# Masks turned and term rows spread by DMA instead of TensorE in 24 of 32 graphs

**Profile.** One profiled execution on the slowest core, in us unless ns is written; L12 is line 12 of the kernel. 1 busy time (PEld: TensorE's weight loads), 2 busy tenths in 40 slices (PEclk: granted clock), 3 DMA queues, 4 the chain that ended last, 5 costly groups with the idle time before them and its releaser, 6 DMA issues.

```text
span 1265.9 us, 26610 instructions
## 1 busy us (share of the span) xinstructions
PE 1234.8 (98%) x8295; PEld 1022.5 (81%) x8295; DVE 996.0 (79%) x4024; ACT 1011.6 (80%) x2785; POOL 914.4 (72%) x1870
## 2 busy tenths in 40 slices
PE   7899999999999999999999999999999999999987
PEld 6677888888888888888888888888888887888775
DVE  3577788787888788888778888888888877888865
ACT  3798787888888888888888888888888887878852
POOL 6677777868778778777777877877877778676641
PEclk9999999999999999999999999999999999999999
DMA  6001111110111110111111011110001120100000
GB/s 212 1 26 35 35 43 43 43 28 17 43 43 43 43 35 18 34 43 43 43 43 24 20 43 43 43 43 26 10 35 43 35 67 10 34 27 19 17 26 34
DMA packets 43580, 47.84 MB, mean 38 GB/s; under 512 B 11184, under 2 KB 38960, under 8 KB 43440
## 3 DMA queue, kind: packets, MB, share of 16 engines
q1 hardware_dynamic: 43440, 46.15, 12.7%
HBM read 37.62 MB, written 8.52 MB: 36 GB/s over the span
## 4 chain that ended last, share of the span: by engine, by line
PE 82%; DVE 7%; ACT 5%; POOL 3%; issue 1%; DMA 1%; DVEq 0%; ACTq 0%; POOLq 0%
PE ps L565 13%; PE ps L577 12%; PE ps L630 8%; PE ps L695 8%; PE ps L686 8%; PE ps L586 7%; PE ps L672 7%; PE ps L643 5%; PE ps L659 4%; PE ps L622 4%; PE ps L608 4%; PE ps L571 2%; DVE z L862 2%; ACT z L797 2%; POOL z L494 1%
## 5 line engine op out<-in xcount | busy, mean ns | idle before, releaser
L494 POOL TENSOR_SCALAR z<-z,rec 128x256 f32<-128x256 f32 x768 | 360.4, 489 | 137.0 <-DVE rec L941 122.1
L797 ACT ACTIVATE z<-z,neg_max 128x256 f32<-128x256 f32 x512 | 253.3, 499 | 32.2 <-DVE neg_max L930 31.8
L565 PE MATMUL ps<-ident,z 128*128 128x128 f32 x1792 | 237.3, 274 | 3.6 <-POOL z L494 2.6
L565 PEld LDWEIGHTS ps<-ident,z 128*128 128x128 f32 x1792 | 205.1, 141 | 26.7 <-POOL z L494 4.3
L930 DVE CUSTOM_DVE_ANT_0 z<-ps,mask_n 128x256 f32<-128x256 f32 x512 | 185.4, 417 | 50.8 <-PE ps L643 46.4
L862 DVE CUSTOM_DVE_ANT_0 z<-pT,mask_t 128x256 f32<-128x256 f32 x256 | 147.3, 632 | 2.6 <-DMA pT<-passing 2.6
L784 ACT ACTIVATE pT<-ps 128x1024 f32<-128x1024 f32 x128 | 129.6, 1017 | 24.5 <-PE ps L659 12.6
L791 ACT ACTIVATE z<-z,neg_max 128x256 f32<-128x256 f32 x256 | 126.4, 498 | 0.7
L586 PE MATMUL ps<-val,pT 128*128 128x259 f32 x512 | 123.1, 384 | 2.9 <-ACT pT L809 2.9
L672 PE MATMUL ps<-w_sb,hT 128*128 128x260 f32 x512 | 123.1, 384 | 1.5 <-ACT hT L746 1.3
L695 PE MATMUL ps<-w_sb,pT 128*128 128x258 f32 x512 | 118.8, 385 | 3.0 <-DVE pT L975 2.8
(11 more groups left out here) (88 smaller groups left out, 2643.4 us busy)
## 6 DMA issues: line engine op xcount, KB each, us to landing
pT<-passing SPq DMA_DIRECT2D x32, 512.0 KB, 4.6
x_in<-in_x SPq DMA_DIRECT2D x32, 256.0 KB, 5.1
qkT<-in_adj SPq DMA_DIRECT2D x32, 256.0 KB, 2.7
out<-x_run SPq DMA_DIRECT2D x32, 256.0 KB, 4.2
w_sb<-in_L_gnn_W SPq DMA_DIRECT2D x3, 256.0 KB, 6.3
w_sb<-in_L_gnn_W SPq DMA_DIRECT2D x1, 512.0 KB, 8.0
passing<-cols SPq DMA_DIRECT2D x32, 4.0 KB, 2.1
pT<-in_L_gnn_a SPq DMA_DIRECT2D x2, 128.0 KB, 5.2
```

What stands on the lines that cost most here:

```text
L494: made = op.tensor_scalar(z[s][:, h % 4, t, :], z[s][:, h % 4, t, :], factor(h, t), 0.0, ALU.mult, ALU.add)
L565: done = tr(halves(b)[:, m, t * P:(t + 1) * P], z[s][:, h % 4, t, m * P:(m + 1) * P], ident[:])
L797: made = fn(z[s][:, h % 4, t, :], z[s][:, h % 4, t, :], ACT.Exp, scale=-1.0, bias=neg_max1[s][:, h, t:t + 1], accum_out=sum1[s][:, h, t:t ...
```

**Timings so far.**

- time, median of 3 runs: 1269.85 us (1267.71 to 1269.88)
- profiled execution: own time: 1267.8 us
- profiled execution: span: 1265.9 us
- TensorE matmuls busy: 1234.8 us (98%)
- ScalarE busy: 1011.6 us (80%)
- VectorE busy: 996.0 us (79%)
- GpSimd busy: 914.4 us (72%)
- chain of waits, share of TensorE: 82%
- DMA queue q1: 46.15 MB, 12.7% of 16 engines

**Computes.**

```python
h = relu(layernorm(x)); Wh = h @ W                        # layer 0
e = leaky(s_i[:, :, None] + s_j[:, None, :])
x = x + leaky(softmax(where(adj > 0, e, -9e15), axis=1) @ Wh)
h = relu(layernorm(x))                                    # layer 1: q, k, v of 8 heads of 32
x = x + relu(softmax(where(adj, q @ k.T / sqrt(32), -inf)) @ v) @ Wo
h = relu(layernorm(x))                                    # layer 2: GAT with 4 heads of 128,
h = elu(gat_layer(h, mask, W1, att_src1, att_dst1, b1))   # then GAT with one head of 256 (2b)
x = x + gat_layer(h, mask, W2, att_src2, att_dst2, b2)
h = relu(layernorm(x))                                    # layer 3
s = leaky_relu(s_src[:, :, None] + s_dst[:, None, :] + attn_b[0])
x = x + softmax(where(adj + eye == 0, -inf, s), axis=-1) @ h
```

**Modification.** Graphs 0 to 2 and 27 to 31 (`BY_PE`) keep the steps on TensorE. In the 24 others two DMA transposes per graph turn the mask (`mtd`), and the row terms of layers 0, 2b and 3 take the way that layer 2 has: a write to memory in runs of four words (`wr0`, `wr3`, `wr4`), a broadcast to all partitions (`br0`, `br3`, `br4`), all issued by SyncE. VectorE then reads the first of every four words from SBUF. `cols3` grows to four words a row. The whole table of times is new, and with it the order of the steps on every engine, the assignment of banks and the spare transposes. Of the tables only `START` is shown.

```diff
@@ -78,7 +78,7 @@
         mask_t = per_slot("mask_t", [P, T, N], bf16)
         val = per_slot("val", [P, T, D + 4])
         cols = per_slot("cols", [P, T, 2, HEADS2])
-        cols3 = per_slot("cols3", [P, T, 2])
+        cols3 = per_slot("cols3", [P, T, HEADS2])
         qkT = per_slot("qkT", [P, 2, C, N])
         z = per_slot("z", [P, 4, T, N])
         pT = per_slot("pT", [P, 4, T, N])
@@ -118,167 +118,179 @@
 
...
-        START = (0.0, 38.38, 77.3, 115.92, 154.1, 193.01, 231.45, 270.05, 308.72, 347.24, 385.85, 424.45, 463.05,
-            501.6, 540.19, 578.74, 617.34, 655.98, 694.51, 733.07, 771.7, 810.23, 848.84, 887.42, 925.9, 964.69,
-            1002.97, 1041.6, 1080.07, 1118.39, 1157.13, 1195.77)
+        START = (0.0, 37.21, 74.08, 110.98, 148.07, 184.91, 221.96, 258.97, 296.02, 333.01, 370.0, 407.04, 444.03,
+            480.96, 517.96, 554.98, 591.95, 628.95, 665.85, 702.91, 739.93, 776.92, 813.89, 850.96, 887.93, 924.91,
+            961.91, 998.68, 1035.74, 1072.51, 1109.93, 1146.81)
...
         }
 
+
+        BY_PE = (*range(3), *range(G - 5, G))
...
@@ -297,6 +309,8 @@
             "rw4": ((ONE, "z4"),), "tz3b": ((ONE, "ex4"),), "ou4": ((TWO, "ad4"),),
         }
 
+        SHORT_WAY = ("mt", "mtE", "rw0", "rw3", "rw4")
+        LONG_WAY = ("mtd", "wr0", "br0", "wr3", "br3", "wr4", "br4")
         ONCE = ("col0", "col1", "col2")
         nth = {name: n for n, name in enumerate(name for who in TIMES for name, _ in TIMES[who])}
         tau = {name: time for who in TIMES for name, time in TIMES[who]}
@@ -306,6 +320,8 @@
 
         def turns(who):
             for _, g, _, name in sorted((planned(name, g), g, tau[name], name) for name, _ in TIMES[who] for g in range(G)):
+                if name in (LONG_WAY if g in BY_PE else SHORT_WAY):
+                    continue
                 if g == 0 if name in ONCE else g >= len(SLOTS) or name not in ("xi", "aj"):
                     yield name, g
 
...
@@ -355,6 +371,7 @@
         ident_made = sem("ident_made")
         columns_made = sem("columns_made")
         adj_loaded, x_loaded, stored = sems("adj_loaded"), sems("x_loaded"), sems("stored")
+        mask_turned = sems("mask_turned")
         passed_out, passed_in = sems("passed_out"), sems("passed_in")
         pe_steps, dve_steps = sems("pe_steps"), sems("dve_steps")
         act_steps, pool_steps = sems("act_steps"), sems("pool_steps")
@@ -365,11 +382,25 @@
         def bank(name, g, i=0):
             return banks[name, g][i]
 
+
+
+        passed, turned = {}, {}
+        for s in SLOTS:
+            count = masks = 0
+            for g in range(s, G, len(SLOTS)):
+                if g not in BY_PE:
+                    masks += 16 * T
+                    turned[g] = masks
+                for layer in ("z0", "z2", "z3", "z4"):
+                    if layer == "z2" or g not in BY_PE:
+                        count += 16
+                        passed[layer, g] = count
+
         def both(name, g):
             return ps[:, bank(name, g):bank(name, g) + 2, :]
 
 
-        passing = nc.dram_tensor("passing", [len(SLOTS), N * HEADS2], fp32, kind="Internal").ap()
+        passing = nc.dram_tensor("passing", [len(SLOTS), 4, N * HEADS2], fp32, kind="Internal").ap()
         x_v = x.rearrange("g (t p) d -> g p t d", p=P)
         adj_v = adj.rearrange("g (t p) n -> g p t n", p=P)
         out_v = out.rearrange("g (t p) d -> g p t d", p=P)
@@ -427,20 +458,52 @@
                              (b3_bc[:], b3)):
                 on_all(dst, src, rows_in)
 
+            def hand_out(s, nth, src):
+                sp.dma_start(passing[s, nth].rearrange("(t p h) -> p t h", p=P, h=HEADS2), src).then_inc(passed_out[s], 16)
+
+            def take_in(s, nth, g):
+                sp.wait_ge(passed_out[s], passed[("z0", "z2", "z3", "z4")[nth], g])
+                sp.dma_start(terms[s], passing[s, nth].partition_broadcast(P)).then_inc(passed_in[s], 16)
+
             for name, g in turns("SP"):
                 s = g % len(SLOTS)
                 if name == "aj":
                     load_adj(g)
                 elif name == "xi":
                     load_x(g)
+                elif name == "mtd":
+                    sp.wait_ge(pool_steps[s], at["masks", g])
+                    for r in range(T):
+                        sp.dma_start(mask_t[s][:, :, r * P:(r + 1) * P], mask_n[s][:, r, :], transpose=True).then_inc(
+                            mask_turned[s], 16)
+                elif name == "wr0":
+                    sp.wait_ge(act_steps[s], at["pjE0", g])
+                    hand_out(s, 0, val[s][:, :, D:D + HEADS2])
+                elif name == "br0":
+                    if g >= len(SLOTS):
+                        sp.wait_ge(dve_steps[s], at["z4", g - len(SLOTS)])
+                    elif s == SLOTS[-1]:
+                        sp.wait_ge(columns_made, 3)
+                    take_in(s, 0, g)
                 elif name == "wr2":
                     sp.wait_ge(dve_steps[s], at["xv0", g])
                     sp.wait_ge(dve_steps[s], at["xv1", g])
-                    sp.dma_start(passing[s].rearrange("(t p h) -> p t h", p=P, h=HEADS2), cols[s][:, :, 0, :]).then_inc(
-                        passed_out[s], 16)
+                    hand_out(s, 1, cols[s][:, :, 0, :])
                 elif name == "br2":
-                    sp.wait_ge(passed_out[s], 16 * (g // len(SLOTS) + 1))
-                    sp.dma_start(terms[s], passing[s].partition_broadcast(P)).then_inc(passed_in[s], 16)
+                    take_in(s, 1, g)
+                elif name == "wr3":
+                    sp.wait_ge(act_steps[s], at["pjE3", g])
+                    hand_out(s, 2, val[s][:, :, D:D + HEADS2])
+                elif name == "br3":
+                    sp.wait_ge(dve_steps[s], at["z2_0", g])
+                    sp.wait_ge(dve_steps[s], at["z2_1", g])
+                    take_in(s, 2, g)
+                elif name == "wr4":
+                    sp.wait_ge(dve_steps[s], at["c4", g])
+                    hand_out(s, 3, cols3[s][:])
+                elif name == "br4":
+                    sp.wait_ge(dve_steps[s], at["z3", g])
+                    take_in(s, 3, g)
                 elif name == "store":
                     sp.wait_ge(dve_steps[s], at["ad4", g])
                     sp.dma_start(out_v[g], x_run[s][:]).then_inc(stored[s], 16)
@@ -460,7 +523,8 @@
             pool.wait_ge(ident_made, 2)
             op.tensor_copy(ident16[:], ident[:]).then_inc(ident_made, 1)
             for s in SLOTS:
-                made = op.memset(val[s][:, :, D + 2:D + 3], 1.0)
+                op.memset(cols3[s][:], 0.0)
+                made = op.memset(val[s][:, :, D + 2:D + 4], 1.0)
             made.then_inc(ident_made, 1)
 
             inner = [0 for s in SLOTS]
@@ -520,7 +584,8 @@
                     pool.wait_ge(dve_steps[s], at["z0", g])
                     open_diagonal(s, mask_t[s])
                 elif name == "dn":
-                    pool.wait_ge(dve_steps[s], at["z1_7", g])
+                    for h in range(HEADS1):
+                        pool.wait_ge(dve_steps[s], at[f"z1_{h}", g])
                     open_diagonal(s, mask_n[s])
                 elif name == "vs":
                     pool.wait_ge(dve_steps[s], at["ri0", g])
@@ -611,9 +676,12 @@
                     pe.wait_ge(columns_made, 1)
                     pe.wait_ge(act_steps[s], at["hTE0", g])
                     done = project(hT[s], C, w0_sb, D + 2, lambda t: ps[:, b + t, 0:D + 2])
-                elif name == "rw0":
-                    pe.wait_ge(act_steps[s], at["pjE0", g])
+                elif name in ("rw0", "rw3"):
+                    pe.wait_ge(act_steps[s], at["pjE0" if name == "rw0" else "pjE3", g])
                     done = spread(b, 0, lambda t: val[s][:, t, D:D + 1])
+                elif name == "rw4":
+                    pe.wait_ge(dve_steps[s], at["c4", g])
+                    done = spread(b, 0, lambda t: cols3[s][:, t, 0:1])
                 elif name == "ou0":
                     pe.wait_ge(act_steps[s], at["ex0", g])
                     pe.wait_ge(pool_steps[s], at["vs", g])
@@ -694,12 +762,6 @@
                         for c in range(CH):
                             done = mm(ps[:, b + t, 0:D + 2], h1T[s][:, c // 2, c % 2, t * P:(t + 1) * P],
                                       w2_sb[:, c, :], start=(c == 0), stop=(c == CH - 1))
-                elif name == "rw3":
-                    pe.wait_ge(act_steps[s], at["pjE3", g])
-                    done = spread(b, 0, lambda t: val[s][:, t, D:D + 1])
-                elif name == "rw4":
-                    pe.wait_ge(dve_steps[s], at["c4", g])
-                    done = spread(b, 0, lambda t: cols3[s][:, t, 0:1])
                 elif name in ("tz2b", "tz3b"):
                     for t in range(T):
                         pe.wait_ge(pool_steps[s], part("sb2b" if name == "tz2b" else "sb3b", g, t))
@@ -895,22 +957,34 @@
```

(42 more changed lines are left out.)

**Outcome.** The kernel now needs 6.2% more time.

The change made the kernel slower: 1347.92 us (median of 4 runs, 1341.75 to 1348.90) against 1269.55 us, a ratio of 1.062 (95% interval 1.060 to 1.064), 78 us more. The prediction was 1235 us.

The account below looks back on a forecast made before the run. The prediction took TensorE to bound the kernel in the middle. From 1270 us it subtracted 38 us for transposes leaving TensorE and added 3 us for stalls: 1235 us, range 1226 to 1258.

Parts of the forecast that it names:

- TensorE bounds the kernel where the change acts: Between 115 and 1030 us TensorE is busy 913.8 of 915 us at full clock; VectorE 747, ScalarE 765, GpSimd 698.
- whatever leaves TensorE there shortens the kernel, as long as the order keeps it fed: In 24 of 32 graphs, six spreading and four mask transposes leave TensorE and shorten the kernel if it stays fed.
- The gain from ten transposes that leave TensorE: Six spreads and four mask transposes per graph save 1.58 us of TensorE, 38 us over 24 graphs.
- VectorE's slower reads: Terms read from SBUF at a stride of four words: 625 ns instead of 420, six times a graph, 1.2 us.
- so it does not take over: VectorE's share goes from 82% to about 88% of a 36 us period, so it does not become the bound.
- The latency of the three new trips: Write 2.1 us, broadcast 4.6 us to land; three trips lengthen a graph's chain 20 us, filled by five graphs in flight.
- the existing round trip of layer 2 already hides: Layer 2's present trip through memory is hidden, since TensorE has almost no idle time.
- The allowance of 3 us: A few microseconds of new stalls, some beside the ends; entered as +3 us in the sum.
- The prediction's other case: Five slots without slack: the longer chain costs 4.0 us per period against 1.6 saved, 58 us more, 1328 us.
- DMA load: DMA engines 13% busy; three more 512 KB broadcasts per graph at most triple that, mask transposes add 128 KB.
- about ten: SyncE was to issue about ten more transfers per graph.

**Why the prediction was wrong.**

The main cause of the 78 us is the way of the term rows (write to memory, broadcast, slower read), in two parts that the runs tell apart. Its lasting part needs no DMA at all: with the old order, masks turned by DMA and the rows read at once from a ready SBUF tile, the kernel took 1302.7 us, against 1265.2 us with the rows left on TensorE, 37 us for nothing but the exchange of six spreads a graph for six slower reads. Its other part is latency: with the changed kernel's broadcasts issued without waiting for the writes to land, 1347.9 us became 1319.2, up to 29 us. That edit also took away the wait of layer 2, which the kernel before has too, and the clock was a little higher (0.994 to 0.999 against 0.986 to 0.991), so the new trips alone are worth less. The two parts do not add up exactly, since they were measured in different orders, and at least 12 us of the 78 stay without a name. The masks do no harm where they have room: turned by DMA in the old order they gave 1265.2 us against 1267.9.

Point by point:

- "TensorE bounds the kernel where the change acts": right for the kernel before: busy 913.8 of 915 us. The sentence that followed, "whatever leaves TensorE there shortens the kernel, as long as the order keeps it fed", carried the forecast on its condition, and the condition failed: afterwards TensorE was busy 864 of 915 us.
- The gain from ten transposes that leave TensorE, 1.58 us a graph, 38 us in all, was mis-sized. It was read from busy time by group, where matmuls overlap. In the chain, where they follow each other, the same ten transposes take 1.0 us, 24 us in all, and four mask transposes 0.22 us; turning the masks by DMA shortened the lap by 0.2 us, not by the 0.4 that the groups gave.
- VectorE's slower reads, 1.2 us a graph, were weighed against its share of busy time, "so it does not take over", and put at nothing in the sum. That is right as to load, 80% busy, and wrong as a conclusion. Each engine goes through a fixed order, and a step that takes 0.2 us longer delays whoever waits for it. With the slower reads GpSimd's adds also went from 482 to 567 ns on average, which was in no term of the sum. This is the step that failed most: instead of nothing it cost, in the old order, all that the spreads' absence gave and 37 us more.
- The latency of the three new trips was to be hidden by other graphs, since "the existing round trip of layer 2 already hides", with 3 us allowed for stalls. Layer 2's trip hid because it stood in an order with room for it; the read was issued when its write had landed, and nothing behind it on SyncE was urgent. After the change SyncE stood still for landed writes 132 us of 700 (66.8 and 32.4 us ahead of the broadcasts of layers 0, 2b and 3, 32.5 us ahead of layer 2's, which had 30.8 before), with mask transposes and a store behind it that other graphs waited for; a store's data had been ready 19.8 us when it was issued. The allowance of 3 us stood where taking the waits away gave back up to 29.
- The prediction's other case, slots without slack, so that a chain 20 us longer gives 1328 us, was nearer in size than the forecast, but it is not what was seen: the lap was held by chains across graphs through in-order queues, not by one graph's own chain.
- DMA load was rightly called small: 27% busy, and broadcasts landed in 4.2 us, before in 4.6. SyncE issues eight more transfers a graph (three writes, three broadcasts, two transposes), not about ten.

GpSimd's adds show how the longer steps look. With the term rows in PSUM they took 479 to 482 ns on average, with the rows read from SBUF 567 to 574; the median stayed between 475 and 482 ns, but about one add in five to one in four took up to 0.9 us, against one in a hundred before (estimates from mean, median and longest). In the old order with ready rows, two adds from 609.92 us on took 1.35 us while VectorE read its terms and its mask from SBUF from 610.38 us on. Those were layer 2's reads, which the kernel before has too, so the traces show that adds and such reads came to overlap, not which of the reads holds up which add. By the Trainium skill, "SBUF — State Buffer", section "Who interferes with whom", a VectorE instruction with two SBUF inputs contends with a GpSimd instruction that reads SBUF, through a shared read interface. The traces agree in direction; no run here shows the contention by itself.

Still open is why the changed kernel with its waits for writes and masks taken away still took 1314.9 us, 47 more than the kernel before: the slower reads go with a like loss in the old order, 37 us, but the new order was never seen with cheap reads, so its own share is not known. Putting the work back on TensorE in the new order (1450.8 us) could not tell, since those steps then stood where TensorE had to wait for them. The granted clock of the changed kernel's profiled execution was 0.986 on average and 0.97 between 800 and 1000 us, against 0.998 and 1.00 before; what that cost was not isolated. If all of TensorE's 1258 busy us stretched by the 1.2%, it would be 15 us, an estimate from above. Three kernels with the slower reads ran at higher clocks in their profiled executions and were still slow: 0.999 (old order, ready rows, 1302.7 us), 0.996 (no waits for writes or masks, 1314.9 us) and 0.997 (the store issued earlier, 1340.2 us), so it is not the main cause.

**What to carry to other kernels.**

Where all engines run fixed orders and one of them is 99.9% busy, as here, the others can have little slack at the hand-over points whatever their busy share says; here VectorE was at 82%. Before moving work off the full engine, count what each replaced step adds to the chain, and test it with the latency taken out (a ready tile) before building the transfers. Read what a step is worth on the full engine from the chain, where steps follow each other, not from the busy time of its group. And keep an in-order DMA queue free of waits for its own landings: what stands behind such a wait belongs to other graphs.

**What the runs showed of the hardware that was not expected.**

- The same VectorE instruction with its mask in SBUF took 420 ns with the term row in PSUM and 622 ns with it in SBUF at a stride of four words; whether place or stride does it was not separated. One of the same kind and size with both inputs in SBUF at a stride of one took 424 ns in the median, which speaks for the stride. GpSimd's add beside it went from 482 to 567 ns on average, with the median at 482: most adds were as fast as before, about one in five took up to 0.9 us.
- A 4 KB write to memory that landed in 2.1 us in the median took 3.0 and 3.3 us in one lap of the changed kernel, and the two mask transposes of a graph landed in 2.3 us in the old order with light traffic and in 3.4 us in the changed kernel; with the store issued earlier one leg of the chain was 4.85 us.
- SyncE takes 1.2 us to issue one mask transpose, where a plain transfer takes 0.34 to 0.46 us.
